# Two-layer graph kernel: 42 of 49 output groups are written during the second layer, the bias added there in a VectorE operation of its own between two choices

### What is the reference?

```python
h = jnp.maximum(_layernorm(x, axis=-1), 0.0)
# layer 0: for each type r, (h[src] * (type == r)) @ weight[r], summed over the edges of each destination
x = x + _L0_gnn_ref(h, L0_gnn_weight, src, dst, edge_type_16)
h = jnp.maximum(_layernorm(x, axis=-1), 0.0)
# layer 1
W = jnp.einsum('rb,bio->rio', w_comp, weight)
msg = jnp.einsum('ni,rio->rno', h, W)[edge_type, edge_src]
s = jax.ops.segment_sum(msg, edge_dst, num_segments=n_nodes)
return x + jax.nn.relu(s + h_bias + h @ loop_weight)
# destinations: dst = min(int(50000 * u ** 2), 49999) for uniform u, sorted
```

### Which lines change?

A group is stored as soon as no later window can reach it. `SHOWS_FROM` sets, for each of the four places of a quad in its turn, the turn from which every quad there shows the next group: the first is shown at quad 24; up to quad 79 these are 24 groups, and each of the quads 80 to 97 shows one more, 42 in all. In the step five quads later VectorE writes the group plus bias into `biased` between the first and the second choice, and takes relu and adds x1 between the second choice and the third. SyncE loads x1 six steps and stores the sum nine steps behind. The x1 of the last seven groups is loaded into seven buffers of its own, from quad 24 on, and ScalarE issues their stores at the end.

A second layer whose windows would reach a group that was already shown takes another pass: `reach` compares each window's first tile with the groups shown by then, and `passes1` is the count for that layer. The positions of the windows (`rel`, `off`) are moved at the start of a pass instead of at its end, and the semaphore for the gathered rows is split into two halves.

```diff
+SHOWS_FROM = (6, 20, 10, 20)
+SHOW_CUTS = tuple(sorted({*SHOWS_FROM, *CUTS}))
 NG = 8
 EPS = 1e-5
...
+def shows(s):
+    return s.live and s.least >= SHOWS_FROM[s.u]
+def shown_before(s):
+    if not isinstance(s.turn, int):
+        return sum((s.turn - f if s.least >= f else 0) + (u < s.u and s.least >= f) for u, f in enumerate(SHOWS_FROM))
+    return sum(max(0, s.turn - f + (u < s.u)) for u, f in enumerate(SHOWS_FROM))
...
+        biased = scratch[:].rearrange("p i t d -> p (i t d)")
+        last_x1 = [shown[:, r] for r in range(RING)]
+        last_x1 += [x_part[:, 2 * r:2 * r + 2].rearrange("p i t d -> p (i t d)") for r in range(2)]
+        last_x1 += [w0[:].rearrange("k p b o -> k (p b o)")]
...
+        quads = [Step(n // RING, n % RING, QUADS) for n in range(QUADS)]
+        SHOWN = sum(shows(q) for q in quads)
+        shown_by_place = [sum(shows(q) for q in quads[u::RING]) for u in range(RING)]
+        assert GROUPS - SHOWN == len(last_x1)
+        lowest = [NG * shown_before(q) for q in quads]
+        REACHES = len(set(lowest))
         HT_LAG, ACC_LAG = 4, 6
+        SHOW_LOAD_LAG, SHOW_STORE_LAG = 6, 9
+        LAST_STORES = len(last_x1) + 1
         X_LAG = 4
         HALF_ACC = NT // 2 * D
...
-            return nc.values_load(passes[0:1, 0:1], engines=[kind], min_val=1, max_val=-(-NT // WINDOWS[0][1]),
+        def load_passes(eng, kind, layer):
+            count = passes1 if layer else passes
+            return nc.values_load(count[0:1, 0:1], engines=[kind], min_val=1, max_val=-(-NT // WINDOWS[0][1]) + layer,
                                   skip_runtime_bounds_check_because="a span of node tiles over WIN")
...
+        def place_uses(w):
+            return w.turn - SHOWS_FROM[w.u] + w.past * shown_by_place[w.u]
...
+            def last_loads(s):
+                first = RING * SHOWS_FROM[0]
+                if s.fixed and s.n == first:
+                    for u in range(RING):
+                        sp.wait_ge(m_x1_out[u], 16 * ((GROUPS - u + RING - 1) // RING))
+                        sp.wait_ge(m_h_out[u], 16 * ((GROUPS - u + RING - 1) // RING))
+                    sp.wait_ge(m_acc, GROUPS)
+                if s.fixed and first <= s.n < first + len(last_x1):
+                    n = SHOWN + s.n - first
+                    sp.dma_start(last_x1[s.n - first], x1_dram[:, n * NG * D:(n + 1) * NG * D]).then_inc(l_x1_in, 16)
+            def show_loads(w):
+                if shows(w):
+                    if not w.fixed or w.turn > SHOWS_FROM[w.u]:
+                        sp.wait_ge(f_out[w.u], place_uses(w) * 16)
+                        sp.sem_inc(held["sp"], 1)
+                    sp.dma_start(dense[:, w.u], x1_dram[:, bass.ds(shown_before(w) * (NG * D), NG * D)]
+                                 ).then_inc(f_x1_in[w.u], 16)
+            def show_stores(w):
+                if shows(w):
+                    sp.wait_ge(f_sum, shown_before(w) + (2 + w.past * SHOWN))
+                    sp.sem_inc(held["sp"], 1)
+                    tiles = dense[:, w.u].rearrange("p (t d) -> p t d", d=D)
+                    sp.dma_start(group_dram(out, shown_before(w)), tiles).then_inc(f_out[w.u], 16)
             def edge_loads(L, layer, index):
-                passes_r = load_passes(sp, mybir.EngineType.SP)
+                passes_r = load_passes(sp, mybir.EngineType.SP, layer)
...
                                     .broadcast_to([D, T * P])).then_inc(L.mask_in[m.u], 16)
+                    if layer == 1:
+                        last_loads(s)
+                        show_loads(s.back(SHOW_LOAD_LAG))
                     if layer == 0 and m.live:
...
                         sp.dma_start(sel[:, c.u], is_b[:, bass.ds(c.n * T, T)]).then_inc(L.sel_in[c.u], 16)
+                    if layer == 1:
+                        show_stores(s.back(SHOW_STORE_LAG))
                 with sp.Fori(0, passes_r) as k:
                     pass_start(sp, L, k)
-                    pipeline(sp, QUADS, L.turn_lag + 1, step, k, head=L.head)
+                    pipeline(sp, QUADS, SHOW_STORE_LAG if layer else L.turn_lag + 1, step, k, head=L.head,
+                             cuts=SHOW_CUTS if layer else ())
+                    if layer == 1:
+                        for u in range(RING):
+                            sp.wait_ge(f_out[u], (k + 1) * (16 * shown_by_place[u]))
+                            sp.sem_inc(held["sp"], 1)
+                        sp.wait_ge(l_x1_in, (k + 1) * (16 * len(last_x1)))
+                        sp.sem_inc(held["sp"], 1)
             sp.wait_ge(ready, 1)
             sp.wait_ge(src_in, 16)
...
             edge_loads(layers[1], 1, src_h)
-            for u in range(RING):
-                sp.wait_ge(m_x1_out[u], 16 * ((GROUPS - u + RING - 1) // RING))
-                sp.wait_ge(m_h_out[u], 16 * ((GROUPS - u + RING - 1) // RING))
-            def last(s):
-                if s.live:
-                    if s.had(RING):
-                        sp.wait_ge(f_out[s.u], s.uses(16, ago=1))
-                        sp.sem_inc(held["sp"], 1)
-                    sp.dma_start(dense[:, s.u], x1_dram[:, bass.ds(s.n * (NG * D), NG * D)]).then_inc(f_x1_in[s.u], 16)
-                w = s.back(2)
...
+            starts = [n for n in range(QUADS) if n == 0 or lowest[n] != lowest[n - 1]] + [QUADS]
+            for n0, n1 in zip(starts, starts[1:]):
+                nc.gpsimd.memset(reach[:, n0 * T:n1 * T], lowest[n0]).then_inc(reach_made, 1)
...
                 with act.Fori(0, passes_r) as k:
                     pass_start(act, L, k)
+                    if layer == 1:
+                        act.wait_ge(L.moved, (k + 1) * MOVES)
                     pipeline(act, QUADS, L.pick_lag, step, k, head=L.head, cuts=CUTS)
...
             edge_scalars(layers[1], 1)
+            for j, x1 in enumerate(last_x1):
+                n = SHOWN + j
+                tiles = x1.rearrange("p (t d) -> p t d", d=D)
+                act.wait_ge(l_sum, j + 1)
+                whole = min((n + 1) * NG, NF) - n * NG
+                act.dma_start(out[n * NG * P:(n * NG + whole) * P, :].rearrange("(t p) d -> p t d", p=P),
+                              tiles[:, 0:whole]).then_inc(l_out, 16)
+                if whole < NG:
+                    act.dma_start(out[NF * P:N, :], tiles[0:NR, whole]).then_inc(l_out, 16)
         @block.vector
...
+                def show(w):
+                    dve.wait_ge(f_x1_in[w.u], (place_uses(w) + 1) * 16)
+                    dve.wait_ge(f_biased, shown_before(w) + (1 + w.past * SHOWN))
+                    tiles = dense[:, w.u]
+                    dve.scalar_tensor_tensor(tiles, biased, 0.0, tiles, ALU.max, ALU.add).then_inc(f_sum, 1)
+                def add_bias(w):
+                    dve.wait_ge(L.added, w.count(each=T))
+                    dve.wait_ge(f_sum, shown_before(w) + (1 + w.past * SHOWN))
+                    final = acc_tiles[:, bass.ds(shown_before(w) * NG, NG)]
+                    dve.tensor_tensor(biased.rearrange("p (t d) -> p t d", d=D), final,
+                                      bias[:].unsqueeze(1).broadcast_to([P, NG, D]), ALU.add).then_inc(f_biased, 1)
...
                     lt, lm, lw = turned.live, picked.live, won.live
                     if lm:
                         choose(picked, 1)
+                    if layer == 1 and shows(s.back(L.add_lag)):
+                        add_bias(s.back(L.add_lag))
+                    if lm:
                         if layer == 0:
                             one_hot(picked, 0)
                             one_hot(picked, 1)
                         choose(picked, 2)
+                    if layer == 1 and shows(s.back(L.add_lag)):
+                        show(s.back(L.add_lag))
                     if lw:
                         at = nc.values_load_multi_w_load_instructions(
...
                 with dve.Fori(0, passes_r) as k:
-                    pipeline(dve, QUADS, L.add_lag - 1, step, k, head=L.head, cuts=CUTS)
-                    dve.wait_ge(L.added, (k + 1) * (QUADS * T))
-                    if layer == 0:
-                        dve.wait_ge(L.x_added, (k + 1) * QUADS)
-                        dve.memset(first_pass[:], 0.0).then_inc(L.moved, 1)
                     for e0, e1, w in edge_tiles_by_window:
                         by = float(w * P) if layer else float(-w * P)
                         dve.tensor_scalar(rel[:, e0:e1], rel[:, e0:e1], by, None, ALU.add).then_inc(L.moved, 1)
                         part = off[:, e0 // T:e1 // T]
                         dve.tensor_scalar(part, part, w * D, LAST, ALU.add, ALU.min).then_inc(L.moved, 1)
-                    dve.wait_ge(L.moved, (k + 1) * (2 * len(WINDOWS) + (layer == 0)))
+                    dve.wait_ge(L.moved, (k + 1) * MOVES + (0 if layer else k))
+                    pipeline(dve, QUADS, L.add_lag, step, k, head=L.head, cuts=SHOW_CUTS if layer else CUTS)
+                    dve.wait_ge(L.added, (k + 1) * (QUADS * T))
```

(98 more changed lines are left out.)

### What does the profiler show before the change?

How to read it: one execution, slowest core, us unless ns; L and a number is a source line. 1 busy time by engine, 2 the same in 40 slices (tenths; PEclk the granted TensorE clock), 3 DMA queues, 4 the chain that set the end, 5 groups by cost and what they waited for, 6 DMA issues and landing times.

```text
span 1351.4 us, 43198 instructions
## 1 busy us (share of the span) xinstructions
PE 1099.8 (81%) x11036; PEld 951.6 (70%) x11036; DVE 1172.2 (87%) x3228; ACT 989.6 (73%) x3140; POOL 844.9 (63%) x869
## 2 busy tenths in 40 slices
PE   0699999999999999985776999999999999997000
PEld 0577777777877888864665888888888888886000
DVE  6699999999999999999993888888888888888665
ACT  4888888888888887736884777777888988997000
POOL 5777777776666676506776777777777777770000
PEclk9999999999999999997997999999999999999555
DMA  4444444444444444404665333333333333330999
GB/s 95 91 98 102 96 95 96 100 96 94 90 93 91 93 96 92 85 9 178 250 249 149 79 79 81 78 77 81 77 79 79 78 79 82 76 73 25 244 255 238
DMA packets 272219, 145.23 MB, mean 107 GB/s; under 512 B 189361, under 2 KB 240689, under 8 KB 272148
## 3 DMA queue, kind: packets, MB, share of 16 engines
q1 hardware_dynamic: 244292, 118.02, 32.6%
q0 software_dynamic: 25088, 25.74, 12.3%
q10 hardware_dynamic: 2768, 0.62, 0.2%
HBM read 104.55 MB, written 38.89 MB: 106 GB/s over the span
## 4 chain that ended last, share of the span: by engine, by line
DVE 23%; issue 22%; PE 21%; POOL 12%; ACT 7%; DMA 7%; DVEq 5%; SPq 1%; ACTq 0%; POOLq 0%
PE ps_y L518 14%; POOL rows L455 11%; DMA out<-dense 6%; DVE msg L811 5%; PE ps_w L534 4%; DVE acc L860 4%; DVE masked L796 3%; DVE hot L832 3%; PE ps_t L507 2%; ACT twice L643 2%; ACT scratch L625 2%; DVE sums L958 1%; DVEq L876 1%; ACT scratch L610 1%; DVE low L822 1%
## 5 line engine op out<-in xcount | busy, mean ns | idle before, releaser
L518 PE MATMUL ps_y<-w,masked 128*128 128x256 f32 x3136 | 723.5, 384 | 24.5 <-DVE msg L811 22.2
L518 PEld LDWEIGHTS ps_y<-w,masked 128*128 128x128 f32 x3136 | 584.6, 191 | 117.5 <-DVE msg L811 42.0
L455 POOL DMA_INDIRECT rows<-in_x,idx x392 | 383.2, 977 | 174.0 <-issue 130.2
L455 POOL DMA_INDIRECT rows<-h_dram,idx x392 | 374.0, 954 | 124.1 <-issue 118.3
L860 DVE TENSOR_TENSOR acc<-ps_w,acc 128x128 f32 (+2 forms) x784 | 265.1, 338 | 37.0 <-PE ps_w L534 13.8
L811 DVE COPY_PREDICATED msg<-sel,ps_y 128x256 f32<-128x256 uint8 x588 | 258.6, 440 | 40.1 <-DVE msg L811 24.7
L796 DVE TENSOR_TENSOR masked<-ps_t,mask 128x512 f32<-128x512 f32 x392 | 268.0, 685 | 24.7 <-PE ps_t L507 22.6
L534 PE MATMUL ps_w<-msg,hot 128*128 128x64 bf16 x2176 | 214.8, 193 | 8.0 <-DVE acc L860 8.0
L643 ACT ACTIVATE twice<-rows,shift,rstd 128x128 f32<-128x128 f32 x392 | 161.5, 482 | 73.7 <-DVE shift L787 71.2
L534 PE MATMUL ps_w<-low,hot 128*128 128x64 bf16 x2176 | 214.7, 193 | 0.0
L534 PE MATMUL ps_w<-rest,hot 128*128 128x64 bf16 x2176 | 214.5, 193 | 0.0
(11 more groups left out here) (78 smaller groups left out, 1087.4 us busy)
## 6 DMA issues: line engine op xcount, KB each, us to landing
mask<-mask_dram SPq DMA_DIRECT2D x784, 64.0 KB
x_dram<-acc SPq DMA_DIRECT2D x49, 256.0 KB, 2.1
h_dram<-shown SPq DMA_DIRECT2D x49, 256.0 KB, 2.0
dense<-x_dram SPq DMA_DIRECT2D x49, 256.0 KB, 3.0
x_part<-in_x SPq DMA_DIRECT2D x97, 128.0 KB
out<-dense SPq DMA_DIRECT2D x48, 256.0 KB, 3.3
rows<-in_x,idx POOLq DMA_INDIRECT x392
rows<-h_dram,idx POOLq DMA_INDIRECT x392
```

What stands on the lines that cost most here:

```text
L455: nc.gpsimd.indirect_dma_start(out=rows[:, s.u, t], out_offset=None, in_=table, in_offset=bass.IndirectOffsetOnAxis(ap=idx[:, s.u, t:t + 1 ...
L518: mm = pe.matmul(ps_y[s.u % 2][:, t].rearrange("e b o -> e (b o)"), masked[:, s.u % 2, p, t * P:t * P + P], weights(p), start=(p == 0), st ...
```

### How long did it take before?

| what | value |
|---|---|
| time, median of 3 runs | 1351.28 us (1350.82 to 1353.94) |
| the profiled execution: its time, its span | 1353.19 us, 1351.4 us |
| busy share: TensorE matmul, VectorE, ScalarE, GpSimd | 81%, 87%, 73%, 63% |
| stages in the span, rounded | first layer to about 640 us, between the layers to 750, second layer to 1242, last groups to 1351.4 |
| loads of x1 for the last stage (`dense<-x_dram`) | 49 of 256 KB, 3.0 us from issue to landing (median) |
| stores of the output (`out<-dense`) | 48 of 256 KB, 3.3 us from issue to landing (median) |

### What was predicted before the run?

The prediction took loads and stores of the 49 groups to set the kernel's end. Saving 93 us there and giving back 18 made 75 us less: 1276 us, range 1262 to 1298.

### Did it help?

The edit saved 5.6% of the run time.

The changed kernel takes 1276.93 us (median of 4 runs, 1276.11 to 1277.49) against 1351.78 us for the kernel before, measured with it: a ratio of 0.9444, with a 95% interval of 0.9427 to 0.946. The profiled execution's span is 1274.6 us, against 1351.4.

The account below looks back on a forecast made before the run.

Parts of the forecast that it names:

- The main cause: Last stretch, about 1242 us to 1351.4: loads and stores of 49 groups set the end; moving 42 takes most of 110 us away.
- The last stage: End of the kernel: one addition 4.8 us, seven sums 4.8, last store 3.3 plus queueing, 17 us left; 93 us saved.
- The 24 pairs before quad 80: Second layer before quad 80: at most one pair in two quads, VectorE idle 24 of 195 us; 4 us charged.
- The 18 pairs of the last quads: Last 18 quads, one pair each: about 0.8 us idle a quad against 1.25 us a pair, 8 us charged.
- The waits that the pair fills: Second layer: part of VectorE's idle time is its own waiting between choices, 20.4 us in 400, which the new operations fill.
- The added traffic: Second layer: the 42 groups' traffic, beside a DMA share of 0.28 to 0.37, may delay gathers and masks, 3 us.
- The set-up: Set-up of the kernel: it gets longer and costs about 3 us.
- The rival: Second layer: two passes run it again, about 480 us, time near 1760 us; called unlikely, chance of slower 0.04.

### Why was the prediction right in its total, and where its terms were off?

In what follows a quad is four tiles of 128 edges, the choices are VectorE's three predicated copies for a quad, and the pair is VectorE's two operations for a group that is written early: the group plus bias, then relu and x1.

**The main cause.** In the kernel before, the 105.0 us behind the last addition were set by the loads of x1 and the stores of the output, not by VectorE. The DMA engines' share there was 0.98. With VectorE's work taken out of that stage it still took 103.0 us; with the transfers cut to an eighth, and all of VectorE's work kept, it took 69.2 us. The change moves 42 of the 49 groups under the second layer, where the DMA share was 0.28 to 0.37 and is now 0.53 to 0.63, and leaves 16.9 us at the end. That is 88.1 us gained, of which 14.6 us are given back in layer two (13.6 up to its last masking and 1.1 behind it, rounded), and 3.3 us more are gained ahead of it: 76.8 us, which is the difference of the spans, 1351.4 and 1274.6 us. The medians, 1351.78 and 1276.93 us, differ by 74.9 us, as the profiled execution of the kernel before was one of its slower ones. The forecast was 75 us.

**The last stage.** What would be left was put at 17 us and measured 16.9, but it is not made up as the sum had it: 4.8 us for an addition, 4.8 for seven sums, 3.3 for a last store and 4 for queueing. Measured were 2.0 us for the pair of the last early group, 3.9 for the addition, 0.7 to ScalarE's first store issue, 7.8 for its eight issues, which hide all sums but the first, and 2.4 behind the last issue. That the two agree is luck. The gain was put at 93 us and measured 88.1, since the prediction counted the stage from 1242 us, while VectorE still added windows until 1246.4.

**The 24 pairs before quad 80.** This step failed in size: 4 us were charged, and quads 42 to 80 alone, into which 18 pairs fall, took 9.3 us longer. The step took VectorE's 24 us of idle time in 195 as room that two neighbouring quads share. In the kernel before the waits of VectorE between 955 and 1150 us were these (who waited, for what; total, times, longest):

```profile
DVE msg L811 <- DVE msg L811: 10.5, 36, 0.6
DVE acc L860 <- PE ps_w L534: 1.1, 3, 0.5
```

Only 1.1 us there is a wait for TensorE's products; 10.5 us are choices waiting for the choice before, and half of the 24 us lies in gaps too short for the list. In the changed kernel a quad with a pair takes about 5.5 us and the next, without one, about 5.0, as before, so the pair's extra half microsecond is not made up. A quad could hardly go faster without a pair: its four gathers start 1.25 us apart on GpSimd's queue, 5.0 us in all. With the pair taken out and the traffic kept, quads 48 to 64 took 81.5 us, against 85.6 in the changed kernel and 81.3 before. With the pair kept and its traffic cut to an eighth, layer two stayed 11.0 us longer than before.

**The 18 pairs of the last quads.** This step was charged 8 us and cost 4.6: 3.5 us up to the last masking and 1.1 behind it. The pair was priced at 1.25 us against 0.8 us of idle time; between the choices it costs VectorE 0.58 us. With the pair taken out, quads 80 to 97 took 92.6 us, 4.8 us less than in the changed kernel.

**The waits that the pair fills.** That the new operations fill the waits between the choices was right, and worth far more than the sum shows. Each choice waits for the one before; a choice behind a choice starts 0.6 to 0.7 us after it, an operation that does not need it 0.34 us after it. So two operations of 0.68 us add 0.58 us. In one piece at the end of the step the pair took 1.62 us, and the kernel took 1306.53 us instead of 1276.93. The Trainium skill's "VectorE: DVE Perf Modes", section "The DRAIN you can't avoid", says: "A next op that is not held starts earlier". The trace agrees: the bias operation, which waits for no choice, starts 0.34 us after the start of a choice that lasts 0.44 us.

**The added traffic.** 3 us were charged for delayed gathers and masks. With the early loads and stores cut to an eighth the kernel took 1275.33 us, 1.6 us less, so the size was about right for the bytes; layer two was 2.6 us shorter, of which 0.8 us lies in its first 24 quads, ahead of this traffic. That gathers or masks were delayed was not shown. "Trainium Kernel Development and Optimization" of the Trainium skill, section "Key Constraints", says that the queues of SyncE, ScalarE and GpSimd run on the same 16 DMA engines and interleave; the trace agrees in that the share of these engines grew to 0.53 and 0.63 while the gathers went on. What the sum left out is the issuing. From quad 48 to quad 80 SyncE took 5.06 us a quad in the kernel before and 5.5 us in the changed one, with all the bytes or an eighth of them, and waited 2.4 us in 200 instead of 13.8. The changed kernel's pace there, 5.3 us a quad, only uses up SyncE's lead. With the pair taken out VectorE caught up with SyncE and waited 8.4 us for x1, and layer two stayed 8.4 us longer than before. So the cost of the pair (11.0 us with an eighth of the bytes) and that of the transfers overlap and do not add up.

**The set-up.** 3 us were charged, and 0.4 us are left of it. The first masking came 3.9 us later (46.6 us against 42.7), but GpSimd's first gather started at 25.1 us against 24.8, and at the ninth quad of the first layer the changed kernel was 0.4 us behind. From there the first layer ran 3.4 us faster, and 0.3 us more were gained between the layers, so that layer two began 3.3 us earlier. The prediction had no term for this gain, and its cause stays open. The split wait for gathered rows, part of the change, is not the reason: with ScalarE's row sums waiting for all four gathered tiles again, the first layer took 541.5 us from its first masking to its last, against 542.0 us, and the kernel 1277.18 us.

**The rival.** A second pass of layer two, some 480 us, did not happen: TensorE ran 11036 matmuls in either kernel, and VectorE 392 maskings.

So that the total came within 1 us of the forecast was luck in part: a gain put 5 us too high met costs put at 18 us that came to 11.3 (14.6 less 3.3).

### What carries over to other kernels?

A last stage with the DMA engines full and the compute engines waiting is worth hiding under a stage whose DMA share is low; what is left is the part that cannot be finished before the last input, and its length is that of the longest chain through it, here the issuing of eight stores. Count what the issuing queue has to do as well: with one load or store more per quad SyncE's issues came close to setting the pace. When work is added to a busy engine, look for the places where the engine waits for its own last result and put the new operations there one by one: here that made the difference between 0.58 and 1.62 us a pair, and 29.6 us in all. Idle time counted over a stretch is no measure of the room: ask which idle time is a wait for another engine, and whether a quad without the new work can go any faster.

### What did the hardware show that was not expected?

VectorE took a dependent operation 0.6 to 0.7 us after the start of the one before, though that one lasts 0.44 us, and an independent one after 0.34 us. Two operations of 0.68 us in these gaps cost 0.58 us together.

One load or store more per quad took SyncE's queue from 5.06 to 5.5 us a quad, and as much with an eighth of the bytes; ScalarE's eight store issues at the end took 7.8 us.
